# 16-head attention on one core: row minima in a first pass, then scores recomputed with the keys on the partitions

### What is the reference?

```
prior   = log(max(count, 1)) - 1e30 * (count == 0)      # S x S, the same for both sequences
lam     = 10 * exp(-5 * u[b]);  hard = lam >= 1
table_b = hard * -prior + (1 - hard) * min(lam, 1) * (1 - pm)
s[h]    = -(x Wq + bq)_h (x Wk + bk)_h^T / 4 + table_b   # scores with the sign turned
out[h]  = softmax(-s[h]) (x Wv + bv)_h;   y = concat(out) Wo + bo
```

### What was edited?

The work of a head is done twice. The first pass still makes the scores with queries on the partitions and VectorE still adds the table to them and takes the row minimum, but the biased scores go to a scrap buffer: only the minima are kept. The minima (as 20 minus minimum, split into three bfloat16 parts) are turned by small matmuls into 12 rows and sent by DMA to rows 96 to 107 of the query tile. The second pass, 21 steps behind, makes the scores again with 128 keys on the partitions and 512 queries in the free dimension; the extra 12 rows bring the minimum in through the same matmul. A sigmoid at about -20 stands in for the exponential (the factor cancels in the division), and its result is already laid out for the values matmul, which now has 512 moving columns. The table enters in one of two ways: for 26 of each 32 tiles as a factor (the sigmoid of the turned table, made once for each 512 queries and used for all 16 heads), multiplied in by GpSimd (20 tiles) or VectorE (6 tiles); for the other 6 tiles as four transposes of the table accumulated in the same PSUM bank ahead of the scores. The transposes of the probabilities, their copies out of PSUM and the table work of GpSimd in this stage go away. The table of each sequence is instead made in the expert stage and stored in DRAM. The loop has 256 + 32 steps where it had 256 + 15, and a step of the second pass handles two tiles of 128 x 512.

```diff
...
+        def get_mask(r):
+            if r >= 2:
+                w.wait_ge(s_off, 2 * r - 2)
+            if r:
+                w.wait_ge(s_pk, 32 + 16 * r)
+            e.dma_start(PMn[r % 2], a["pmaskn"][r]).then_inc(s_pk, 16)
+
         def put(r):
-            w.wait_ge(s_diff, r + 1)
-            e.dma_start(LBt[4 * r:4 * r + 4].rearrange("g m s p -> m (g s) p"), lbt.rearrange("m (x p) -> m x p", p=P)).then_inc(s_lb, 16)
-
+            for b in range(B):
+                w.wait_ge(s_bias, 2 * r + b + 1)
+                e.dma_start(Adt[b][4 * r:4 * r + 4].rearrange("g m s p -> m (g s) p"), Ad_sb[b].rearrange("m (x p) -> m x p", p=P)).then_inc(s_lb[b], 16)
...
         def differ(r):
             w.wait_ge(s_log, r + 1)
-            e.tensor_tensor(lbt, lbt, lbw, ALU.subtract).then_inc(s_diff, 1)
+            then(e.tensor_tensor(lbt, lbt, lbw, ALU.subtract))
+            for b in range(B):
+                w.wait_ge(s_off, 2 * r + b + 1)
+                e.scalar_tensor_tensor(out=Ad_sb[b], in0=lbt, scalar=SP_[:, b:b + 1], in1=Ad_sb[b], op0=ALU.mult, op1=ALU.add).then_inc(s_bias, 1)
...
+        def unmasked(r):
+            w.wait_ge(s_pk, 48 + 16 * r)
+            for b in range(B):
+                if r:
+                    w.wait_ge(s_lb[b], 16 * r)
+                e.tensor_scalar(Ad_sb[b], PMn[r % 2], NLD[:, b:b + 1], LD_[:, b:b + 1], ALU.mult, ALU.add).then_inc(s_off, 1)
...
+            if q in (3, 6):
+                unmasked(q // 3 - 1)
+        unmasked(2)
+        unmasked(3)
...
+    NB, NG, NZ = 4, 16, 256
+    LAG, VL = 21, 4
+    NS = NZ + 32
...
+    ring = Ring(K.sem("e_filled"), {"act": K.sem("e_emptied_act"), "dve": K.sem("e_emptied_dve")}, [4, 5, 6])
...
+    def row_turn(s):
+        return at_group(s, 17)
+
+    def gathered(s):
+        return at_group(s, LAG + VL + 18)
+
+    def summed(s):
+
+        v = s - LAG - VL
+        return (v // 16, v % 16 // 2) if 0 <= v < NZ and v % 2 else None
+
+    def o_copy(s):
+        return at_group(s, LAG + VL + 16)
+
+    def again(s):
+
+        v = s - LAG
+        return (2 * v, 2 * v + 1) if 0 <= v < NZ else ()
+
+    WI = {0: 0, 1: 1, 2: 2, 4: 3, 5: 4, 6: 5, 7: 6}
+
+    def tile_of(n):
+
+        return n // 32, n % 32 // 4, n % 4
+
+    def weighted_by(n):
+
+        _, k, hl = tile_of(n)
+        if k == 3 or (k == 7 and hl in (0, 2)):
+            return "pe"
+        return "dve" if hl == 3 and k != 7 else "pool"
...
+        def get_rows(G):
+            w.wait_ge(*ring.emptied(("m", G)))
+            w.wait_ge(s_m, 16 * G)
+            e.dma_start(Q6[G % 3][96:108], Mrow[G % 2][0:12].unsqueeze(1).broadcast_to([12, 4, 512])).then_inc(s_m, 16)
...
         def scores(z):
-            m, h = z // 16, z % 16
+            G, t, hl = z // 16, z % 16 // 4, z % 4
+            i, g4 = G // 4, G % 4
             w.wait_ge(s_ttr, z - 1)
-            w.wait_ge(s_q6[m % 2], 96 * (m // 2) + 96)
-            w.wait_ge(s_k6[h // 4], 96 * (m // TB_) + 96)
+            w.wait_ge(s_q6[G % 3], 96 * (G // 3) + 96)
+            w.wait_ge(s_k6[g4], 96 * (i // 2) + 96)
             for n in range(2):
-                i = e.matmul(PS[:, SBK[z % 2] + n, :], Q6[m % 2][0:96, h, :], K6[m // TB_][0:96, h, 512 * n:512 * n + 512], start=True, stop=True)
-            i.then_inc(s_sc, 1)
-
-        def turn(z):
-            w.wait_ge(s_exp, z + 1)
-            for g in range(2):
-                r = (ring, ring1)[g]
-                i = group(("t", z, g), r)
-                for j in range(4):
-                    h = e.transpose(PS[:, i, P * j:P * j + P], Sb[z % 3][:, 512 * g + P * j:512 * g + P * j + P], ident)
-                h.then_inc(r.sem, 1)
-
-        def values(z, ks):
-            b, h, g = z // 16 // TB_, z % 16, z % 16 // 4
-            for d in range(4):
-                w.wait_ge(*ring.emptied(("t", z + d, 0)))
-                w.wait_ge(*ring1.emptied(("t", z + d, 1)))
-            w.wait_ge(s_ot, z // 4)
+                h = e.matmul(PS[:, SBK[z % 2] + n, :], Q6[G % 3][0:96, hl, P * t:P * t + P], K6[0:96, 4 * g4 + hl, 512 * n:512 * n + 512], start=True, stop=True)
+            h.then_inc(s_sc, 1)
+
+        def score_t(n):
+            G, k, hl = tile_of(n)
+            i, g4 = G // 4, G % 4
+            b = group(("s", n))
+            own = weighted_by(n) == "pe"
+            if own:
+                kk = k // 4
+                part_in(w, i, kk)
+                for t in range(4):
+                    e.matmul(PS[:, b, P * t:P * t + P], AF[:, t, kk, :], ident, start=t == 0, stop=False, is_transpose=True)
+            w.wait_ge(s_w, 64)
+            w.wait_ge(s_m, 16 * G + 16)
+            e.matmul(PS[:, b, :], K6[0:108, 4 * g4 + hl, P * k:P * k + P], Q6[G % 3][0:108, hl, :], start=not own, stop=True).then_inc(ring.sem, 1)
+
+        def mask(i, t, half):
+            b = group(("w", i, t, half))
+            table_in(w, i, t)
+            for j, k in enumerate((4, 5, 6, 7) if half else (0, 1, 2)):
+                h = e.transpose(PS[:, b, P * j:P * j + P], A4[:, t, P * k:P * k + P], ident)
+            h.then_inc(ring.sem, 1)
+
+        def rows(G):
+            b = group(("m", G))
+            w.wait_ge(s_wq, 2)
+            w.wait_ge(s_side, G + 2)
+            for t in range(4):
+                h = e.matmul(PS[0:12, b, P * t:P * t + P], mp[:, t, :], identb, start=True, stop=True)
+            h.then_inc(ring.sem, 1)
+
+        def values(G, k):
+            b, g4 = G // 8, G % 4
+            w.wait_ge(s_ot, G)
             w.wait_ge(*pring.emptied(("V", b, 3)))
             w.wait_ge(s_one, 2)
-            w.wait_ge(s_oz, 1)
-            for k in ks:
-                for d in range(4):
-                    i = e.matmul(PS[32 * d:32 * d + 17, OBK, P * g:P * g + P], V4[b][:, k, h + d, :], Pt[(z + d) % 8][:, P * k:P * k + P], start=k == 0, stop=k == 7)
-            if ks[-1] == 7:
-                i.then_inc(s_val, 1)
-
-        def gather(m):
-            w.wait_ge(s_ot, 4 * m + 4)
-            i = group(("g", m))
-            for j in range(4):
-                h = e.transpose(PS[:, i, P * j:P * j + P], OT[:, P * j:P * j + P], ident)
+            w.wait_ge(s_side, 1)
+            for hl in range(4):
+                n = 32 * G + 4 * k + hl
+                weighted(w, n)
+                h = e.matmul(PS[32 * hl:32 * hl + 17, OBK, :], V4[b][:, k, 4 * g4 + hl, :], Pt[n % 16], start=k == 0, stop=k == 7)
+            h.then_inc(s_val, 1)
...
+            tiles = again(s)
+            if tiles:
+                score_t(tiles[0])
+            if s < NZ:
+                scores(s)
+            if tiles:
+                score_t(tiles[1])
+            if summed(s):
+                values(*summed(s))
+            if mask_turn(s):
+                mask(*mask_turn(s))
+            if row_turn(s) is not None:
+                rows(row_turn(s))
...
-        def expo(z):
-            w.wait_ge(s_ttr, z + 1)
-            e.activation(Sb[z % 3], Sb[z % 3], ACT.Exp, bias=mr[:, z % 4:z % 4 + 1], scale=-1.0).then_inc(s_exp, 1)
-
-        def values(z, ks):
-            g, m = z % 16 // 4, z // 16
-            if ks[-1] != 7:
-                return
-            w.wait_ge(s_val, z // 4 + 1)
-            if m:
-                w.wait_ge(*ring.filled(("g", m - 1)))
-            e.copy(OT[:, P * g:P * g + P], PS[:, OBK, P * g:P * g + P]).then_inc(s_ot, 1)
-
-        def close(b, k):
-            key = ("c", b, k)
+        def expo(n):
+            key = ("s", n)
+            w.wait_ge(s_val, (n - 16) // 4 + 1)
             i = group(key)
-            if k < 4:
-                e.copy(Ots[b][:, k % 2, 512 * (k // 2):512 * (k // 2) + 512], PS[:, i, :]).then_inc(ring.into(key), 1)
+            if weighted_by(n) == "pe":
+                h = e.activation(Pt[n % 16], PS[:, i, :], ACT.Sigmoid, bias=c20, scale=-1.0)
             else:
-                c, n = (k - 4) // 2, k % 2
-                e.activation(X4T[b][:, c, 512 * n:512 * n + 512], PS[:, i, :], ACT.Identity, bias=cv("bo", c)).then_inc(ring.into(key), 1)
+                h = e.activation(Pt[n % 16], PS[:, i, :], ACT.Sigmoid, scale=-1.0)
+            h.then_inc(ring.into(key), 1)
+
+        def mask(i, t, half):
+            key = ("w", i, t, half)
+            if half:
+                stored(w, 2)
+                stored(w, 3)
+            if i >= 2:
+                weighted(w, 128 * (i - 1) - 1)
+            w.wait_ge(s_one, 3)
+            m, lo = (4, 3) if half else (3, 0)
+            e.activation(W[i % 2][:, lo:lo + m, P * t:P * t + P], PS[:, group(key), 0:P * m].rearrange("p (k x) -> p k x", k=m), ACT.Sigmoid,
+                         bias=c20, scale=-1.0).then_inc(ring.into(key), 1)
+
+        def rows(G):
+            key = ("m", G)
+            w.wait_ge(s_m, 16 * (G - 1))
+            e.copy(Mrow[G % 2][0:12], PS[0:12, group(key), :]).then_inc(ring.into(key), 1)
...
         def biased(z):
-            m = z // 16
-            if z >= 3:
-                w.wait_ge(*ring1.filled(("t", z - 3, 1)))
```

(229 more changed lines are left out.)

224 lines of the change are left out of this document (134 added, 90 removed).

### What did one profiled run look like?

One profiled execution on the slowest core, in us unless ns is written; L12 is line 12 of the kernel. 1 busy time (PEld: TensorE's weight loads), 2 busy tenths in 40 slices (PEclk: granted clock), 3 DMA queues, 4 the chain that ended last, 5 costly groups with the idle time before them and its releaser, 6 DMA issues.

```text
span 1819.5 us, 41280 instructions
## 1 busy us (share of the span) xinstructions
PE 1775.7 (98%) x17114; PEld 1277.6 (70%) x17114; DVE 1077.6 (59%) x2325; ACT 924.8 (51%) x1697; POOL 536.8 (30%) x962
## 2 busy tenths in 40 slices
PE   7999999999999999999999999999999999999998
PEld 3567677656766657777777777766777777777776
DVE  4676733361342268889888788834555544445445
ACT  2413232213343147888888888845555544445522
POOL 3352220041100451211121111014545544445512
PEclk8999999999999999999999999999999999999999
DMA  6100003023353586410103101000000000010001
GB/s 194 26 24 2 4 1 135 10 71 118 116 182 102 169 221 143 76 42 22 42 22 105 39 22 42 2 24 2 2 2 2 2 1 2 2 31 2 2 1 47
DMA packets 90492, 93.55 MB, mean 51 GB/s; under 512 B 35330, under 2 KB 75714, under 8 KB 90178
## 3 DMA queue, kind: packets, MB, share of 16 engines
q1 hardware_dynamic: 84050, 79.13, 15.5%
q0 software_dynamic: 3456, 9.44, 2.0%
q10 hardware_dynamic: 2800, 2.34, 0.4%
HBM read 67.82 MB, written 23.07 MB: 50 GB/s over the span
## 4 chain that ended last, share of the span: by engine, by line
PE 91%; DVE 4%; ACT 2%; DMA 1%; issue 1%; POOL 0%; SPq 0%; DVEq 0%; ACTq 0%
PE PS L1894 13%; PE PS L1262 8%; PE PS L1908 7%; PE PS L1271 7%; PE PS L2237 6%; PE PS L1885 6%; PE PS L2315 5%; PE PS L2292 4%; PE PS L2242 3%; PE PS L2276 3%; PE PS L614 3%; PE PS L706 2%; PE PS L2322 2%; PE PS L565 2%; PE PS L2354 2%; PE PS L713 2%
## 5 line engine op out<-in xcount | busy, mean ns | idle before, releaser
L2068 DVE CUSTOM_DVE_ANT_0 arena<-PS,arena 128x1024 f32<-128x1024 f32 x256 | 311.9, 1219 | 56.1 <-PE PS L1885 55.4
L1993 ACT ACTIVATE arena<-arena 128x1024 f32<-128x1024 f32 x256 | 297.0, 1160 | 7.2 <-DVE arena L2068 6.8
L1894 PE MATMUL PS<-arena 128*128 128x128 f32 x2048 | 277.3, 278 | 1.2 <-ACT arena L1993 1.0
L1894 PEld LDWEIGHTS PS<-arena 128*128 128x128 f32 x2048 | 227.8, 141 | 60.8 <-issue 26.5
L2519 POOL TENSOR_SCALAR arena<-arena 128x384 f32<-128x384 f32 (+1 forms) x256 | 142.8, 569 | 252.1 <-DVE arena L2428 252.1
L2400 ACT ACTIVATE arena<-arena 128x385 f32<-128x385 f32 (+1 forms) x256 | 151.4, 593 | 128.7 <-DVE arena L2437 128.7
L1989 ACT COPY arena<-PS 128x512 f32<-128x512 f32 x298 | 169.9, 585 | 58.8 <-PE PS L1894 56.2
L1885 PE MATMUL PS<-arena 96*128 96x512 bf16 x512 | 153.4, 380 | 0.9 <-DVE arena L2068 0.5
L2437 DVE CUSTOM_DVE_ANT_0 arena<-PS,arena 128x384 f32<-128x384 f32 (+1 forms) x256 | 123.2, 538 | 52.3 <-PE PS L2279 39.9
L2075 DVE COPY arena<-PS 128x512 f32<-128x512 f32 x214 | 146.9, 687 | 1.9 <-PE PS L1894 1.8
L1262 PE MATMUL PS<-arena 128*128 128x512 f32 x320 | 142.8, 604 | 1.7 <-ACT arena L1414 1.0
(11 more groups left out here) (342 smaller groups left out, 3026.7 us busy)
## 6 DMA issues: line engine op xcount, KB each, us to landing
arena<-in_L_ffn_W SPq DMA_DIRECT2D x16, 1024.0 KB, 7.4
arena<-prior SPq DMA_DIRECT2D x16, 512.0 KB, 4.2
parts<-arena SPq DMA_DIRECT2D x24, 256.0 KB, 5.5
arena<-parts SPq DMA_DIRECT2D x96, 64.0 KB, 2.9
arena<-parts SPq DMA_DIRECT2D x48, 128.0 KB, 8.4
prior<-arena SPq DMA_DIRECT2D x4, 1024.0 KB, 5.6
ye<-arena SPq DMA_DIRECT2D x7, 512.0 KB, 3.0
ya<-arena SPq DMA_DIRECT2D x7, 512.0 KB, 4.9
```

What stands on the lines that cost most here:

```text
L1894: h = e.transpose(PS[:, i, P * j:P * j + P], Sb[z % 3][:, 512 * g + P * j:512 * g + P * j + P], ident)
L1993: e.activation(Sb[z % 3], Sb[z % 3], ACT.Exp, bias=mr[:, z % 4:z % 4 + 1], scale=-1.0).then_inc(s_exp, 1)
L2068: e.tensor_tensor_reduce(Sb[z % 3], ps, Ab[m % 2], 1.0, 3e38, ALU.add, ALU.min, mr[:, z % 4:z % 4 + 1]).then_inc(s_ttr, 1)
```

### What were the times without the change?

| | us |
|---|---|
| median of 3 runs | 1824.27 (1821.35 to 1832.99) |
| span of the profiled execution | 1819.5 |
| TensorE matmul busy (PE) | 1775.7 (98%) |
| VectorE busy (DVE) | 1077.6 (59%) |
| ScalarE busy (ACT) | 924.8 (51%) |
| GpSimd busy (POOL) | 536.8 (30%) |
| attention loop in the chain of waits, first to last step | about 690 to 1198 from the start of the span |

### What was expected?

TensorE was taken to bound the loop before, three engines near 1.6 us a step after. Stretches of 26, 395 and 44 us made 465, with the end 470 against 508, 38 us less: 1785 us, 8 in 10 between 1745 and 1835.

### Did it help?

Change in run time: +4.5%.

The kernel became slower: a median of 1907.21 us (1906.15 to 1908.24, 4 runs) against 1824.49 us, a ratio of 1.045 with a 95% interval from 1.0424 to 1.0477. The span of its profiled execution is 1906.4 us, 86.9 us more than before.

A forecast was written before the change was run, and what follows sets the result against it.

The forecast's parts named there:

- splits and divisions: VectorE's share of a loop step after the change: 0.1 us within 1.58 us.
- 1.49 us of GpSimd's work for a step: GpSimd in the loop: 1.25 products a step at half of 2381 ns, about 1.58 us with waits.
- that way to slower: GpSimd's products slow to 1.6 us each beside VectorE; loop 2.0 us a step, about 1850 us; slower by over 1% 0.15.
- the place of the wait in TensorE's order: Order rival, from the experiments: rows turned three steps later end TensorE's 74 us of waits, about 1840 us; no chance given.
- A late delivery of GpSimd's results: Rival from the experiments: TensorE and the buffers wait for GpSimd's results; without that 1790 to 1830 us; no chance given.
- TensorE's own step: TensorE in the loop after: scores, second scores, values, transposes, factors, rows and gather, 1.6 us a step.
- the loop's at 1.68: Loop step with three engines not overlapping perfectly: 1.68 us, for 235 steps 395 us.
- The end: Last 32 steps at GpSimd's and ScalarE's 1.3 to 1.5 us, some 44 us; about 5 us of end and projection stay.
- The move of the table into the expert stage: Adds VectorE and GpSimd work beside a full TensorE; charged nothing, range widened upward.
- three engines near the same pace: Loop step after: TensorE 1.6 us, VectorE 1.58 us, GpSimd about 1.58 us.

### Why was the prediction wrong?

The forecast was 1785 us, 39 us faster. The kernel took 1907 us, 83 us slower.

**The main cause** is a chain of five small VectorE instructions that TensorE waits for. After each group of 16 steps VectorE splits the row minima (20 - minimum) into three bfloat16 parts, and TensorE turns the parts into rows before it goes on. Alone, each of the five takes 0.17 to 0.19 us on its 128 x 16 tile. Beside GpSimd, which runs products of 1.27 us without a gap, 71 of the 80 took 1.17 to 1.25 us, and every one of these ended 0.03 to 0.05 us after a product had ended. The chain was 6.1 us instead of 1.05 in eleven groups and 5.1 us in four (the first group was split before GpSimd's first product), and TensorE stood for 73.7 us in 16 waits of up to 5.8 us. With the split written as one instruction and all else left, GpSimd's products included, the kernel took 1817.3 us, 90 us less; that is more than the whole 83 us by which the change had made the kernel slower. The stretch from the first to the last minimum went from 546.9 to 459.8 us (before the change: 500.2).

**Why 90 us, when the waits are 74.** TensorE's clock fell behind each wait. The chain of waits of the changed kernel right behind one of them (L2262 is the last of the five instructions, L2054 the rows, L2025 scores, L2040 scores of the second pass, L2066 values):

```profile
821.03 1.20 DVE arena L2262
...
822.37 0.58 PE PS L2054 x4
822.96 0.54 PE PS L2040
823.49 0.95 PE PS L2025 x2
824.45 0.43 PE PS L2040
824.87 1.43 PE PS L2066 x8
...
829.18 0.44 PE PS L2025 x2
829.62 0.22 PE PS L2040
829.84 0.98 PE PS L2066 x8
```

For some 3.9 us two score matmuls take 0.95 us instead of 0.44 and one of the second pass 0.54 or 0.43 instead of 0.22: half of the full speed, 1.2 in place of 2.4 GHz. From these pieces about 1.7 us are lost behind a wait (0.32 + 0.51 + 0.21 + 0.45, and 0.2 for the four matmuls of the rows, 0.58 us here and 0.38 with the split in one instruction); taken for all 16 waits, an estimate from this one, that is 27 us. Over 100 us of the loop the granted clock was 0.90; with the split in one instruction it was 1.00. Waits and clock together would be some 100 us, more than the 90 that were measured: with the split in one instruction TensorE waits 4 us more for minima (19.8 against 15.9), and where the rest went was not traced.

**Point by point.**

- *The split was put at a tenth of a microsecond a step and on no one's path.* This is the step that failed. The forecast put splits and divisions together at 1.6 us a group as a share of VectorE's busy time; the split alone took 6.1 us from its first start to its last end, and TensorE had nothing else to do in its fixed order while it ran. The cost of a dependent chain is the time from its first start to its last end, read for the engine that stands behind it; a sum of busy times doesn't show it.
- *GpSimd was seen as the one that VectorE slows down.* The forecast took 1.49 us of GpSimd's work for a step from a row of before, and feared 1.6 us for a product. It was 1.36 us for a product, 1.70 us for a step. (The forecast gave 1850 us for that way to slower; its own terms, 75 us on top of 1785, make 1860.) The larger harm went the other way: VectorE's 128 x 512 product took 1.29 us in place of 0.69, its 16-column instructions 1.2 in place of 0.19. The row minimum, which reads one operand from PSUM and one from SBUF, stayed at 1217 ns (1219 before). The Trainium skill, page "SBUF — State Buffer", section "SBUF: two separate sides", says that a port pair shared by VectorE and GpSimd is held for a whole instruction by whichever starts first, a GpSimd instruction or one of VectorE that runs in a two-port mode or has two SBUF inputs, and that the other is fully blocked. The trace agrees: what waited had all its inputs in SBUF, and the 71 slow small instructions all ended 0.03 to 0.05 us after a product of GpSimd. In which mode VectorE ran those with one input no trace shows.
- *Contention slows an engine, but that alone is not what the time paid for.* With VectorE's 96 products left out (123.6 us of its time) the kernel still took 1887.1 us, since TensorE still waited 64.4 us for splits.
- *It was not the place of the wait in TensorE's order either.* With the rows turned three steps later the kernel took 1858.0 us. TensorE no longer waited for the rows, but 44.4 us for minima (15.9 before), five times 4.35 us for the minimum that VectorE took behind a slow split; it gained where 7 of the 16 splits met an idle GpSimd and took 1.05 us.
- *A late delivery of GpSimd's results was a rival and is not the cause.* With GpSimd squaring a scrap tile, and almost nobody waiting for it, the kernel took 1874.7 us and TensorE still waited 42.8 us for splits.
- *TensorE's own step was put at 1.6 us, the loop's at 1.68.* With GpSimd's products left out TensorE was busy 99% at full clock and a step took 1.75 us. By the starts of its matmuls in that run, each piece with the pauses behind it, this is 0.45 for the scores, 0.51 for the second scores, 0.48 for the values, 0.21 for the transposes of table and factors and 0.10 for rows, gather and output projection; 0.44, 0.44, 0.45, 0.25 and 0.05 were forecast. No piece is far off; the pauses and the projection of the first sequence, which had no term, make most of the difference. With the split in one instruction a step took 1.83 us (438.7 us from the first to the sixteenth split, 15 groups of 16 steps), with products of 1.40 us that kept GpSimd busy 89 to 96% of the loop's windows. The gain over the 1.96 us a step of the kernel before (500.2 us for 255 steps) was so 0.13 to 0.21 us; 0.23 was forecast, from 1.91 us read in one window to 1.68.
- *The end was nearly right.* 44 us of second pass and 5 of projection were forecast behind the last minimum, 53.3 us passed (20.6 before), about 30 of them a run of 22 GpSimd products. It stays a cost of the design: without GpSimd's products it was still 40.1 us, since the second pass runs 21 steps behind.
- *The move of the table into the expert stage was charged nothing.* The loop began 7.2 us later. In the five experiments it began between 694.6 and 699.5 us. What in the earlier stages took this time was not tried.

So with its worst fault taken away the change is worth 7 us, 0.4% (0.2 to 0.5%): in the profiles the loop gains 40.4 us (500.2 to 459.8) and the start and the end take 38.7 of them back (9.6 and 29.1). A gain of 39 us would not have come even then.

### What carries over to other kernels?

When work moves to GpSimd, look at every small VectorE instruction with all operands in SBUF that another engine waits for: count it as one whole GpSimd instruction (here 1.2 us instead of 0.19), times the length of its dependent chain. Shorten such a chain first (here five instructions could be one, because a shift that is equal for a whole row needs no exact value), and before you move its reader to a later place, look for what else waits for the engine that runs the chain: here the next minimum did, and TensorE stood for it instead. And when a forecast has three engines near the same pace, look for the waits that come once in a group: they are small in any sum of busy time, but each stops the engine that was the bound and takes some clock from it afterwards.

### What did the runs show of the hardware?

- A VectorE instruction of 16 columns in SBUF took about as long as a product of GpSimd when products ran without a gap: 1.17 to 1.25 us, and 0.17 to 0.19 us without them. A gap of 0.14 us between two products was enough for one of them to pass (0.186 us); the next took 0.93 us or more.
- The blocking is mutual but not equal: GpSimd's product took 1275 ns with VectorE's products left out and 1359 ns with them; VectorE's took 689 ns without GpSimd's and 1287 ns with them. The minimum, with one operand in PSUM, took 1217 ns beside GpSimd's products and 1221 ns without them.
- After a wait of 4 to 5 us TensorE's matmuls ran at half speed for some 4 us. In the windows of the loop from 750 to 1150 us the granted clock was 0.90 or 0.91 with these waits and 1.00 with the split in one instruction.
